# Attention passes without engine loops, additions between the maxima; f32 key rows and one-operation filter one-hots

## The edit

In the edge attention the loops of DVE, ACT, PE, SP and, in S, POOL are replaced by steps written out for all 104 groups (`one_by_one`), with constants for addresses and waits where the loop's register stood; the block numbers of `node_tiles` still come from registers. DVE's order becomes: penalty of n+1, addition 0, two maxima, addition 1, two maxima, addition 2, scan, addition 3, then L1302, L1303 and the subtraction. In the filter the two operations of 128x512 with a wait between them become four `tensor_scalar` of 128x128, each of which compares with the tile's keys and multiplies by its weights. In graph attention the key rows are f32, from a second DRAM table, which the sort by target writes beside the first. The edge attention keeps the bf16 table. Declarations left out:

```diff
@@ -352,6 +352,7 @@
         blank = ph.sb("blank", [P, NT * 2 * P], F16)
         p_tr = ph.ps("p_tr", [P, 4, P])
         loct = ph.sb("loct", [P, len(TR), P], BF16)
+        loct32 = ph.sb("loct32", [P, len(TR), P])
         filled, loaded, blanked, tr_ready, tr_done, loc_stored = (
             ph.sem(x) for x in ("filled", "loaded", "blanked", "tr_ready", "tr_done", "loc_stored"))
         block = ph.block()
@@ -371,7 +372,8 @@
             sp.wait_ge(tr_done, 1)
             for k, (t, n) in enumerate(TR):
                 sp.dma_start(C.loc["D"][t:t + n, :], loct[0:n, k, :]).then_inc(loc_stored, 16)
-            sp.wait_ge(loc_stored, 16 * len(TR))
+                sp.dma_start(C.loc32[t:t + n, :], loct32[0:n, k, :]).then_inc(loc_stored, 16)
+            sp.wait_ge(loc_stored, 2 * 16 * len(TR))
 
         @block.gpsimd
         def _(pool):
@@ -410,6 +412,7 @@
             j.match_low(V, dve)
             dve.wait_ge(tr_ready, 1)
             for k, (t, n) in enumerate(TR):
+                nc.vector.tensor_copy(loct32[0:n, k, :], p_tr[0:n, k, :])
                 last = nc.vector.tensor_copy(loct[0:n, k, :], p_tr[0:n, k, :])
             last.then_inc(tr_done, 1)
 
@@ -923,8 +926,8 @@
...
@@ -959,10 +962,11 @@
                 if weights is None:
                     one_hot(nc, C, side, oh[:, u], i, u).then_inc(oh_ready, 1)
                     return
-                one_hot(nc, C, side, oh[:, u], i, u).then_inc(raw_ready, 1)
-                dve.wait_ge(raw_ready, nth(i, u))
-                w = weights[:, tiles(i, u)].unsqueeze(2).to_broadcast([P, G, P])
-                nc.vector.tensor_tensor(oh[:, u], oh[:, u], w, ALU.mult).then_inc(oh_ready, 1)
+                for k in range(G):
+                    t = i * (U * G) + u * G + k
+                    last = nc.vector.tensor_scalar(oh[:, u, k, :], C.iota_row[:], C.rec[side][:, bass.ds(t, 1), 1],
+                                                   weights[:, bass.ds(t, 1)], ALU.is_equal, ALU.mult)
+                last.then_inc(oh_ready, 1)
 
             def step(i, u, before=U, left=U):
                 if left:
@@ -998,7 +1002,7 @@
         msg = ph.sb("msg", [P, U, G, W])
         oh = ph.sb("oh", [P, U, G, P])
         oht = ph.sb("oht", [P, U, GS], BF16)
-        rowb = ph.sb("rowb", [P, U, GS], BF16)
+        rowb = ph.sb("rowb", [P, U, GS])
         ring = ph.sb("ring", [P, U, G], I32)
         z = ph.sb("z", [P, U, G, H])
         rm = ph.sb("rm", [P, 1])
@@ -1024,7 +1028,7 @@
 
         @block.sync
         def _(sp):
-            load_key_rows(sp, C.loc["D"], rowb, rows_loaded, oht_ready)
+            load_key_rows(sp, C.loc32, rowb, rows_loaded, oht_ready)
 
         @block.vector
         def _(dve):
@@ -1175,6 +1179,12 @@
             ahead(0, 1)
             turn_max(0, 1)
             turns(pe, step)
+
+
+def one_by_one(step):
+
+    for n in range(NG):
+        step(n // U, n % U, before=n, left=NG - 1 - n)
 
 
 def attention_pass(nc, C, name, a, side, ht, acc, run, cont):
@@ -1233,7 +1243,7 @@
         else:
             @block.gpsimd
             def _(pool):
-                turns(pool, lambda i, u, before=U, left=U: take_nodes(pool, i, u, before))
+                one_by_one(lambda i, u, before=U, left=U: take_nodes(pool, i, u, before))
 
         @block.sync
         def _(sp):
@@ -1245,13 +1255,12 @@
                 rows = C.attr[side].rearrange("(n p g) f -> n p g f", p=P, g=G)[bass.ds(i * U + u, 1)].squeeze(0)
                 sp.dma_start(g[:, u, :, 0:F], rows).then_inc(gathered[u], 16)
 
-            for u in range(U):
-                load(0, u)
-            with sp.Fori(1, NG // U) as i:
-                for u in range(U):
+            for n in range(NG):
+                i, u = n // U, n % U
+                if i:
                     sp.wait_ge(pen_ready, nth(i - 1, u))
                     sp.wait_ge(acc_done, nth(i - 1, u))
-                    load(i, u)
+                load(i, u)
 
         @block.vector
         def _(dve):
@@ -1282,22 +1291,25 @@
                 nc.vector.scalar_tensor_tensor(here, here, f[:, u, s:s + 1], ps[u][:, s, 0:W], ALU.mult,
                                                ALU.add).then_inc(acc_set, 1)
 
-            def greatest(i, u, add_last):
+            def greatest(i, u, add_next):
 
                 done = nth(i, u, LINKS) - LINKS + START
                 dve.wait_ge(pen_ready, nth(i, u))
                 wait_apart(dve, products, nth(i, u))
                 for k in range(G):
                     tile = slice(k * P, (k + 1) * P)
+                    if k == 2:
+                        add_next(1)
                     most = nc.vector.tensor_tensor_reduce(out=low[:, u % 2, tile], in0=p_l[u % 2][:, tile], in1=pen[:, u % 2, tile],
                                                           scale=1.0, scalar=-BIG, op0=ALU.add, op1=ALU.max,
                                                           accum_out=mt[:, k:k + 1])
                 most.then_inc(chain, 1)
-                add_last()
+                add_next(2)
                 t0 = i * (U * G) + u * G
                 dve.wait_ge(chain, done + 1)
                 nc.vector.tensor_tensor_scan(run[:, bass.ds(t0 + 1, G)], cont[:, bass.ds(t0, G)], mt[:],
                                              run[:, bass.ds(t0, 1)], ALU.add, ALU.max).then_inc(chain, 1)
+                add_next(3)
                 dve.wait_ge(chain, done + 2)
                 nc.vector.tensor_tensor(old[:], run[:, bass.ds(t0, G)], cont[:, bass.ds(t0, G)], ALU.add).then_inc(chain, 1)
                 nc.vector.tensor_scalar(nmn[:, u], run[:, bass.ds(t0 + 1, G)], -SCALE, None, ALU.mult)
@@ -1306,21 +1318,18 @@
 
             def step(i, u, before=U, left=U):
 
-                adding = before >= 3
-                if adding:
+                if left >= 1:
+                    penalty(*behind(i, u, 1))
+                if before >= 3:
                     back = behind(i, u, -3)
                     nt = node_tiles(dve, C, side, *back)
                     add(*back, nt, 0)
-                if left >= 1:
-                    penalty(*behind(i, u, 1))
-                if adding:
-                    add(*back, nt, 1)
-                greatest(i, u, lambda: add(*back, nt, 2) if adding else None)
-                if adding:
-                    add(*back, nt, 3)
+                    greatest(i, u, lambda s: add(*back, nt, s))
+                else:
+                    greatest(i, u, lambda s: None)
 
             penalty(0, 0)
-            turns(dve, step)
+            one_by_one(step)
             for u in (U - 3, U - 2, U - 1):
                 nt = node_tiles(dve, C, side, NG // U - 1, u)
                 for s in range(G):
@@ -1351,7 +1360,7 @@
                     take_weights(*behind(i, u, -1), before=before - 1)
 
             take_rows(0, 0)
-            turns(act, step)
+            one_by_one(step)
             take_weights(NG // U - 1, U - 1)
 
         @block.tensor
@@ -1397,7 +1406,7 @@
 
             pe.wait_ge(opened, 1)
             turn_rows(0, 0)
-            turns(pe, step)
+            one_by_one(step)
             sums(NG // U - 1, U - 2)
             turn_weights(NG // U - 1, U - 1)
             sums(NG // U - 1, U - 1)
@@ -2381,6 +2390,7 @@
             C.cnt[s] = sb(f"cnt{s}", [P, NT])
             C.loc[s] = nc.dram_tensor(f"loc{s}", [T, P], BF16).ap()
             records[s] = nc.dram_tensor(f"records{s}", [SLOTS, RW], F32).ap()
+        C.loc32 = nc.dram_tensor("loc32", [T, P], F32).ap()
         C.rec["D"] = sb("recD", [P, T, RW])
         index_s = sb("indexS", [P, T], I32)
         C.index["D"], C.index["S"] = C.rec["D"][:, :, 4].bitcast(I32), index_s[:]
```

More of the change, by code:

```diff
@@ L925, in sum_pass @@
         ps = [ph.ps(f"ps{u % 2}", [P, G, 256]) for u in range(2)] * (U // 2)
-        indexed, oh_ready, raw_ready, acc_done, acc_set, squared = (
-            ph.sem(x) for x in ("indexed", "oh_ready", "raw_ready", "acc_done", "acc_set", "squared"))
+        indexed, oh_ready, acc_done, acc_set, squared = (
+            ph.sem(x) for x in ("indexed", "oh_ready", "acc_done", "acc_set", "squared"))
         gathered = [ph.sem(f"gathered{u}") for u in range(U)]
```

## The computation

```python
h = jnp.maximum(_layernorm(x, axis=-1), 0.0)
x = x + gat(h, edges, edge_weight1)      # two graph attention layers: 8 heads, then 1
h = jnp.maximum(_layernorm(x, axis=-1), 0.0)
x = x + gcn(h, edges)                    # three convolutions with a gate from squared differences
h = jnp.maximum(_layernorm(x, axis=-1), 0.0)
x = x + edge_attention(h, edge_attr, edges)
h = jnp.maximum(_layernorm(x, axis=-1), 0.0)
x = x + edge_filter(h, edges, edge_weight)
```

```python
logits = jnp.sum(two_edge * node_attr[out_idx], axis=1, keepdims=True) / scale
seg_max = jax.ops.segment_max(logits, out_idx, num_segments=N)
ex = jnp.exp(logits - seg_max[out_idx])
denom = jax.ops.segment_sum(ex, out_idx, num_segments=N)
agg = jax.ops.segment_sum(two_edge * ex / denom[out_idx], out_idx, num_segments=N)
```

```python
messages = weights[:, None] * x[sender]
agg = jax.ops.segment_sum(messages, receiver, num_segments=n_nodes)
```

## Baseline

| | us |
|---|---|
| median of three runs | 6225.8 (6222.57 to 6230.85) |
| the profiled execution | 6226.78 |
| its span, from the first to the last instruction | 6225.2 |
| edge attention D, stretch of | 437 |
| edge attention S, stretch of | 366 |
| graph attention passes, stretches of | 570 and 560 |
| filter pass, stretch of | 564 |

### One profiled run, no edit

One profiled execution on the slowest core, in us unless ns is written; L12 is line 12 of the kernel. 1 busy time (PEld: TensorE's weight loads), 2 busy tenths in 40 slices (PEclk: granted clock), 3 DMA queues, 4 the chain that ended last, 5 costly groups with the idle time before them and its releaser, 6 DMA issues. The chain is left out here.

```text
span 6225.2 us, 88064 instructions
## 1 busy us (share of the span) xinstructions
PE 3322.0 (53%) x20872; PEld 2526.1 (41%) x20873; DVE 3566.1 (57%) x13168; ACT 1060.5 (17%) x3183; POOL 3413.7 (55%) x4209
## 2 busy tenths in 40 slices
PE   2000210015665666266628978978966778853333
PEld 1000110004454555255524545545665677752333
DVE  8000930049996777566767347346367678864444
ACT  0000000005552111011100000000014556620000
POOL 4776467726787777277710722713704553306775
PEclk9999995558886555555558878978988899975555
DMA  7000000005664333233337648847804444411112
GB/s 302 3 3 15 13 16 14 3 13 166 195 196 125 77 78 69 42 78 76 76 41 142 167 105 157 191 100 155 195 7 116 128 124 122 114 31 52 50 50 45
DMA packets 929472, 568.06 MB, mean 91 GB/s; under 512 B 598770, under 2 KB 873436, under 8 KB 925148
## 3 DMA queue, kind: packets, MB, share of 16 engines
q1 hardware_dynamic: 811868, 351.32, 23.0%
q0 software_dynamic: 117248, 212.96, 14.2%
HBM read 384.62 MB, written 179.43 MB: 91 GB/s over the span
## 5 line engine op out<-in xcount | busy, mean ns | idle before, releaser
L256 POOL DMA_INDIRECT recordsS<-sortS_rS,sortS_addrS x416 | 439.1, 1055 | 248.9 <-issue 124.3
L849 POOL DMA_INDIRECT fild_g<-table,fild_ring x416 | 425.5, 1023 | 258.8 <-ACT fild_ring L863 133.9
L849 POOL DMA_INDIRECT gatBp_g<-table_head,gatBp_ring x416 | 416.5, 1001 | 237.0 <-issue 119.2
L849 POOL DMA_INDIRECT gatAp_g<-table_heads,gatAp_ring x416 | 427.4, 1027 | 137.4 <-issue 123.7
L256 POOL DMA_INDIRECT recordsD<-sortD_rD,sortD_addrD x392 | 401.1, 1023 | 183.3 <-issue 119.1
L913 PE MATMUL fild_ps<-fild_g,fild_oh 128*128 128x128 f32 x832 | 213.2, 438 | 393.3 <-DMA fild_g<-table,fild_ring 307.2
L824 ACT CAST pairs_blk<-pairs_p_b 128x512 f16<-128x512 f32 x512 | 284.0, 587 | 723.5 <-PE pairs_p_b L811 715.1
L809 PE MATMUL pairs_p_b<-pairs_blk,pairs_oh 128*128 128x256 f16 x1024 | 291.2, 311 | 176.0 <-DVE pairs_oh L796 172.0
L913 PEld LDWEIGHTS fild_ps<-fild_g,fild_oh 128*128 128x128 f32 x832 | 185.2, 328 | 421.1 <-DVE fild_oh L965 166.0
L155 POOL DMA_INDIRECT gcn0e_held_attr<-in_edge_attr,recD x160 | 157.5, 984 | 311.6 <-POOLq L86 263.2
L155 POOL DMA_INDIRECT gcn2e_held_attr<-in_edge_attr,indexS x160 | 157.3, 983 | 252.4 <-POOLq L86 204.0
(11 more groups left out here) (682 smaller groups left out, 10252.9 us busy)
## 6 DMA issues: line engine op xcount, KB each, us to landing
gcnw_strip<-pairs SPq DMA_DIRECT2D x150, 800.0 KB, 6.3
pairs<-pairs_blk SPq DMA_DIRECT2D x768, 64.0 KB
pairs<-sortD_blank SPq DMA_DIRECT2D x27, 1600.0 KB, 38.2
attD_g<-attrD SPq DMA_DIRECT2D x104, 256.0 KB, 4.2
attS_g<-attrS SPq DMA_DIRECT2D x104, 256.0 KB, 3.7
pairs<-pairs_blk POOLq DMA_DIRECT2D x256, 64.0 KB
attrD<-pairs_held_attr POOLq DMA_DIRECT2D x58, 256.0 KB, 2.7
gatAp_rowb<-locD SPq DMA_DIRECT2D x104, 128.0 KB, 3.0
```

The costliest lines, as they stand in the source:

```text
L256: pool.indirect_dma_start(self.rec_dram, bass.IndirectOffsetOnAxis(ap=self.addr[:, c:c + 1], axis=0), self.r[:, c, :], None, bounds_check= ...
L849: pool.indirect_dma_start(rows(u, k), None, table, bass.IndirectOffsetOnAxis(ap=ring[:, u, k:k + 1], axis=0)).then_inc(gathered[u], 16)
```

## Timing with the edit

The kernel now needs 1.6% less time.

The changed kernel takes 6127.0 us (median of 4 executions, 6121.3 to 6128.3), the kernel before 6225.1 us beside it; the ratio is 0.9839, with a 95% interval of 0.9822 to 0.9856. The profiled execution has a span of 6126.0 us, 99.2 less than the 6225.2 of before. Three executions in what follows, of 6801, 7706 and 8762 us where the others of the same kernel lie within 0.3% of one another, are left out of all figures.

What follows compares the result with a forecast made beforehand. Attention was taken as bound by D's loop-jump stalls and a two-group ring, the filter by POOL's gathers. -66 + 0.5 - 27 + 2 + 2.6 = -88 us gave a median of 6138 us, range 6085 to 6190.

Steps and rivals of the forecast that it cites:

- D's jumps: Edge attention, side D: unrolling removes stalls from refetching loop code at each jump back; D goes from 417 to 351, -66 us.
- The additions: Edge attention: additions moved between the maxima lengthen L to 2.0 us, giving 3.41 us a group; S +0.5 us.
- the ring: Edge attention: dependence cycle C + L between DVE and ACT/PE, spanning two groups; 6.38 / 2 = 3.19 us a group before.
- C: Edge attention: from one group's subtraction through ACT and PE to the maxima two groups on; 4.82 us, forecast unchanged.
- L: Edge attention: DVE's time from a group's first maximum to its own subtraction; 1.56 us, forecast to become 2.0.
- Rival one: Edge attention: additions fill DVE's gaps, so both passes run at 3.19 us a group; 45 us less, 6093; chance 0.19.
- the 3.40 of the loop: S's looped pace in us a group, against 3.19 at its unrolled end; addresses in registers were the suggested cause.
- The filter: Filter stage: four short one-input one-hots disturb POOL's gathers less, 1.019 to 0.953 us each; -27 us, bounds -33 to +12.
- Rival three: Filter: the four one-hots hold POOL as one block, +12 us for -27; total 6177; chance 0.12.
- f32 key rows: Graph attention: longer key comparisons, 0.42 us for 0.379, mostly hidden behind gathers; +2 us for both passes, bounds 0 to 16.
- a longer hold can lengthen gathers: Graph attention: longer DVE comparisons may slow POOL's gathers, costing 0 to 8 us a pass.
- The sort's tail: End of the D sort: four more copies and four more issues on SP before the stage ends; +2.6 us.

## Review

### Why the prediction was right

6138 us was forecast, 6127.0 measured, 11 below. The mechanisms of the first three steps were shown; that of the fourth was wrong. By its steps:

1. **D's jumps**: -66 forecast, -64.0 measured. Right, and the cause, told from 66 fetches to 9, was shown by the shift of 24 instructions.
2. **The additions**: 3.41 us a group forecast, 3.414 and 3.435 measured. Right in the ring: C of 4.82 stayed, L went to 2.06. Mis-sized by 0.06: addition 3 covers next to nothing, as L grew by 0.50 for two additions of 0.26. S was forecast +0.5 and took +5.9: 3.3 us from the pace, and 2.6 behind the last penalty, which now stands at the head of its step, so that more of the last group comes after it. Rival one, the old pace of 3.19 under the new order, has fallen, and its reverse is shown: with the old order both passes run at 3.2. One reading under this step was off: the 3.40 of the loop was put down to registers in addresses alone, where 0.44 us a group was waiting ahead of addition 0; how that divides between the pair of additions and the registers stays open.
3. **The filter**: -27 forecast; from first to last gather 550.9 to 520.8 us, -30.1. The mis-sized term was the gather: 0.953 forecast, 0.944 in the steady stretch, the lower bound of that step. The one-hot was mis-sized too and didn't matter:

```profile
L852 POOL DMA_INDIRECT fild_g<-table,fild_ring x369 | 348.5, 944 | 112.5 <-issue 112.5
...
L967 DVE TENSOR_SCALAR fild_oh<-iota_row,recD,fil_wt 128x128 f32<-128x128 f32 x368 | 103.6, 367 | 4.0 <-issue 4.0
```

0.367 us for 0.286, so 1.47 for the four, off the path. The warning of the Trainium skill, "SBUF — State Buffer", section "Who interferes with whom", that one-input operations of this kind can shut GpSimd out for their whole length, doesn't show: a gather that starts in one would wait for its end, up to 0.37 us, and of the pass's 416 gathers 78 do start in one and take 0.950 us on average, as the others do. Rival three has fallen. The prediction also had the held gather of the earlier trace rows disagree with what this section says of two-input operations. But the gather reads its indexes from fild_ring in SBUF, so it may be one of the GpSimd reads that the section does name; no run here tells.

4. **f32 key rows**: +2 forecast, -13.5 measured in the first pass, and outside the bounds of 0 to +16. The step that failed is "a longer hold can lengthen gathers": I priced the hold of the comparison itself, and left the two longer operations where they were.

```profile
L852 POOL DMA_INDIRECT gatAp_g<-table_heads,gatAp_ring x416 | 411.8, 990 | 137.4 <-issue 125.2 <-ACT gatAp_ring L866 11.6 <-DVE gatAp_msg L1087 0.6
...
L1044 DVE TENSOR_SCALAR gatAp_oht<-gatAp_rowb,iota_col 128x512 bf16<-128x512 f32 x104 | 54.5, 524 | 0.0
L1052 DVE TENSOR_REDUCE gatAp_z<-gatAp_p_st 128x32 f32<-128x96 f32 x104 | 26.7, 257 | 84.7 <-DMA gatAp_g<-table_heads,gatAp_ring 83.9 <-PE gatAp_p_st L1153 0.4
```

The comparison took 0.524 us (0.42 forecast) and DVE's wait for gathers fell from 113.7 to 83.9 us, so it was hidden as said. But its length moved what comes behind it, and that was worth more than its own cost. A bound below nothing was due here.

5. **The sort's tail**: +2.6 forecast; the first memset of the S sort starts at 622.89 after 620.12, +2.8.

```profile
620.12 0.41 DVE L261 MEMSET sortSr_zeroS<- 128x416 f32 x1 [3.37 <-PEq L86]
...
622.89 0.41 DVE L261 MEMSET sortSr_zeroS<- 128x416 f32 x1 [5.30 <-PEq L86]
```

By the table of first starts the errors add up as +0.9 (sort and what follows it), -15.9 (graph attention and convolutions, -13.9 for +2), +2.0 (D), +5.4 (S), -3.7 (filter and output): -11 us, the distance of forecast and median. That it came so near is in part luck: +8.3 us of errors stand against -19.6.

### What to carry to other kernels

Where two engines hand work back and forth, find the ring and count how many groups it spans: an instruction put inside it costs its length over that number, even if it covers a wait of its own engine, and the same instruction outside it is free until that engine's own work fills the period. Operations that wait for one another are cheap only with something between them, so before moving one, look at what it stood beside. Beside a POOL that issues gathers without a break, cut DVE's operations of 0.7 us into pieces as long as DVE has room: here that gave 30 us in the filter and 7.5 and 11.9 us in the graph attention passes.

### What the runs showed of the hardware that I had not expected

The same loop lost or kept 64 us of stalls by 24 instructions ahead of it. A gather that starts in a DVE operation of 0.69 us took 1.27 us on average for 0.944, beside operations of 0.29 us 0.952, and an added 0.19-us memset that does nothing made a POOL-bound pass 19 us shorter. Four additions, each waiting for the one before, took 1.74 us in a row up to the next instruction, and 4 x 0.26 = 1.04 apart.
